# Reordering the tail of an attention step: spread transposes, next-input transposes, copies and context product

## What was changed

Three orders are changed, with no instruction added, removed or resized. On TensorE the spread transposes go behind values block 2 and score block 1, and the transposes of the next input go ahead of score block 2. On ScalarE the copy of the spread transposes goes behind the exponentials of block 0, and the copy of the next input's transposes goes ahead of the exponentials of block 1. On VectorE the context product goes behind biased block 2. The waits of each helper are the same as before.

```diff
 # ScalarE, step()
                     pT_evac(i - 1, 2)
                     pT_evac(i - 1, 3)
+                if front:
+                    exp(i, u, 0)
                 if back:
                     r_evac(i - 1)
-                if front:
-                    exp(i, u, 0)
                 if late:
                     x2T_evac(i - 2)
+                if nxt:
+                    x1T_evac(i + 1)
                 if front:
                     exp(i, u, 1)
-                if nxt:
-                    x1T_evac(i + 1)
                 if front:
                     v_evac(i)
 # TensorE, step()
                 if back:
                     context(i - 1, 1 - u, 3)
-                    spread_sums(i - 1)
                     values(i - 1, 2)
                 if front:
                     scores(i, 1)
                 if back:
+                    spread_sums(i - 1)
                     values(i - 1, 3)
                 if late:
                     turn_xn2(i - 2, batch)
+                if nxt:
+                    turn_x(i + 1)
                 if front:
                     scores(i, 2)
-                if nxt:
-                    turn_x(i + 1)
                 if front:
                     scores(i, 3)
 # VectorE, step()
                 if gate is not None:
                     gates(gate)
+                if front:
+                    biased(i, u, 2)
                 if back:
                     normalise(i - 1)
                 if front:
-                    biased(i, u, 2)
                     biased(i, u, 3)
```

## The computation

```python
h = tok(x)                                   # softmax over 4 groups, weighted sum -> (16, 128, 256)
y = layernorm(h)
q, k, v = heads(y @ Wq.T), heads(y @ Wk.T), heads(y @ Wv.T)      # 16 heads of 16
scores = einsum('bhqd,bhkd->bhqk', q, k) * 16 ** -0.5 + position_bias
ctx = einsum('bhqk,bhkd->bhqd', softmax(scores), v)
h = h + merge(ctx) @ Wo.T
y = layernorm(h)
g = top2(softmax(y @ Wg + bg)), normalised to sum 1
h = h + einsum('bte,bted->btd', g, gelu(y @ W1 + b1) @ W2 + b2)
```

## Baseline

| | before |
|---|---|
| time, median of 3 runs | 598.87 us (595.17 to 598.93) |
| profiled execution, its time / span | 598.07 us / 596.0 us |
| PE busy | 509.7 us (86%) |
| PEld busy (weight loads) | 417.1 us (70%) |
| DVE busy | 250.2 us (42%) |
| ACT busy | 271.6 us (46%) |
| POOL busy | 223.4 us (37%) |
| mean granted TensorE clock | 0.953 |

### One profiled run, no edit

How to read it: one execution, slowest core, us unless ns; L and a number is a source line. 1 busy time by engine, 2 the same in 40 slices (tenths; PEclk the granted TensorE clock), 3 DMA queues, 4 the chain that set the end, 5 groups by cost and what they waited for, 6 DMA issues and landing times.

```text
span 596.0 us, 12723 instructions
## 1 busy us (share of the span) xinstructions
PE 509.7 (86%) x3490; PEld 417.1 (70%) x3491; DVE 250.2 (42%) x1076; ACT 271.6 (46%) x1003; POOL 223.4 (37%) x198
## 2 busy tenths in 40 slices
PE   1325888999999999994699999999999999999980
PEld 1213466656766665562699998999999999999970
DVE  1568766778787877864112231111111111111110
ACT  1011886887788778775124333333333333333310
POOL 2279302222256336343223266333333333333221
PEclk9778988999999999997799999999999999999996
DMA  8952000221203021325656666566666666666614
GB/s 246 311 178 71 2 19 19 90 75 34 90 20 90 18 89 36 90 62 164 206 182 177 178 176 178 168 183 174 182 177 176 177 176 176 177 178 181 178 18 150
DMA packets 50853, 78.51 MB, mean 132 GB/s; under 512 B 10384, under 2 KB 39328, under 8 KB 50624
## 3 DMA queue, kind: packets, MB, share of 16 engines
q1 hardware_dynamic: 39104, 66.28, 34.4%
q0 software_dynamic: 8592, 10.58, 10.5%
q10 hardware_dynamic: 3120, 1.23, 0.9%
HBM read 68.27 MB, written 11.90 MB: 135 GB/s over the span
## 4 chain that ended last, share of the span: by engine, by line
PE 46%; issue 28%; POOL 15%; DMA 6%; DVE 1%; ACTq 1%; ACT 1%; POOLq 0%; SPq 0%; DVEq 0%
PE psVO L954 21%; PE psS L942 11%; PE psP L942 11%; POOL fold L446 5%; POOL meta_dram L413 4%; POOL kbd L256 3%; DMA fold<-xn_dram,sel 2%; POOL rstd L404 2%; DMA xw<-in_x 2%; PE psQK L930 2%; DMA rel_dram<-prob 1%; DMA sum_dram<-fold,sel 1%; ACT prob L590 0%; DMA meta_dram<-meta,pos 0%; PE psQK L773 0%
## 5 line engine op out<-in xcount | busy, mean ns | idle before, releaser
L954 PE MATMUL psVO<-xw,prob 128*128 x624 | 142.0, 381 | 0.8 <-DVE fold L1313 0.8
L954 PEld LDWEIGHTS psVO<-xw,prob 128*128 128x128 f32 x624 | 115.5, 190 | 16.0 <-issue 1.2
L491 POOL DMA_INDIRECT sum_dram<-fold,sel x39 | 62.1, 1592 | 167.5 <-DMA sel<-meta_dram 123.2
L590 ACT ACTIVATE prob<-prob,smin 128x128 f32<-128x128 f32 x256 | 99.5, 394 | 13.3 <-DVE smin L1094 11.5
L678 ACT ACTIVATE prob<-psS,b1T 128x128 f32<-128x128 f32 x160 | 45.6, 369 | 104.0 <-PE psS L942 103.7
L678 ACT ACTIVATE prob<-psP,b1T 128x128 f32<-128x128 f32 x152 | 43.3, 373 | 85.8 <-PE psP L942 85.8
L404 POOL TENSOR_TENSOR rstd<-ve,minus_half 128x1 f32<-128x1 f32 x32 | 31.8, 993 | 129.0 <-DVE ve L1055 129.0
L942 PEld LDWEIGHTS psS<-fold,w1c 128*128 128x128 f32 x640 | 76.3, 196 | 1.9 <-DVE fold L1308 1.0
L942 PE MATMUL psS<-fold,w1c 128*128 128x128 f32 x640 | 76.9, 280 | 0.6 <-DVE fold L1308 0.6
L796 PE MATMUL psS<-kbd,qkT 128*128 128x512 f32 x128 | 70.1, 632 | 6.5 <-DVE smin L1094 4.6
L942 PEld LDWEIGHTS psP<-fold,w1c 128*128 128x128 f32 x608 | 70.7, 192 | 3.0 <-DVE fold L1308 2.1
(11 more groups left out here) (161 smaller groups left out, 564.9 us busy)
## 6 DMA issues: line engine op xcount, KB each, us to landing
w1c<-in_L_ffn_W SPq DMA_DIRECT2D x39, 1024.0 KB
xw<-in_x SPq DMA_DIRECT2D x16, 512.0 KB, 9.3
xw<-in_L_ffn_W SPq DMA_DIRECT2D x8, 1024.0 KB, 6.2
sum_dram<-h_all SPq DMA_DIRECT2D x17, 128.0 KB
xn_dram<-xn SPq DMA_DIRECT2D x16, 128.0 KB, 1.8
out<-sum_dram SPq DMA_DIRECT2D x4, 512.0 KB, 5.7
kbd<-rel_dram ACTq DMA_DIRECT2D x4, 256.0 KB, 9.4
relb<-in_L_ffn_b SPq DMA_DIRECT2D x1, 1024.0 KB, 7.1
```

Of the source, the lines that this page charges most:

```text
L491: pool.indirect_dma_start(out=sum_dram.ap()[0:EARLY_B * S if j < EARLY else N_TOK + P, :], out_offset=bass.IndirectOffsetOnAxis(ap=row_no[ ...
L590: i = act.activation(blk, blk, ACT.Exp, bias=smin[:, k:k + 1], scale=-1.0, accum_out=ssum[:, k:k + 1])
L954: i = pe.matmul(psVO[:, 0:D], hT[u][:, c * P:(c + 1) * P], xw2[:, bass.ds(e * (HC * D) + c * D, D)], start=(c == 0), stop=(c == HC - 1))
```

## Forecast, written ahead of the run

No engine was taken as saturated; VectorE's in-order step tail and the chained copies and score blocks set the period. 0.85 us in 14 steps, 12 us, less about 1 us in step 15, gives 11 us: 610 us, between 602 and 616.

## Timing with the edit

Slower: a run takes 2.5% more time than it did.

| | before | after |
|---|---|---|
| time, median of 10 runs each | 598.47 us (595.17 to 599.83) | 613.53 us (612.09 to 614.45) |
| ratio, 95% interval | | 1.0254 (1.0236 to 1.0272) |
| profiled execution, its time / span | 598.07 / 596.0 us | 616.18 / 614.2 us |
| PE busy | 509.7 us | 519.9 us |
| DVE busy | 250.2 us | 250.2 us |

The kernel became 15.1 us slower (613.53 less 598.47). VectorE's busy time is the same to the tenth, so on VectorE the time came in as waits.

What follows compares the result with a forecast made beforehand.

Steps and rivals of the forecast that it cites:

- Score block 1 comes sooner: On TensorE, score block 1 issues about 1.1 us sooner, removing VectorE's 1.25 us wait; at most 1.25 us a step.
- Block 2 comes later: Score block 2 reaches VectorE near 187.35 instead of 186.51, 0.84 us later, behind ScalarE's copy and the next input's transposes.
- The context product lengthens the tail: On VectorE, the 0.42 us product now follows block 2; less 0.15 us idle, the step's tail ends about 1.1 us later.
- The period: Each of the 14 steps with both a previous and a next image grows by 0.85 us, 12 us in all.
- a wait on the value projection: VectorE's wait for the value projection, 3.9 us over 11 steps, absorbs about 0.25 us of the later tail.
- A term was too large: ScalarE: ScalarE carries the copy in its dense stretch and moves by 0.6 to 1 us.
- The 1 us given back at the end: Step 15, which has no next image, gives back about 1 us.
- The rival: TensorE and ScalarE, not VectorE's tail, set the period; 0.6 us a step saved, 590 us; chance of faster 0.08.

Runs made afterwards that it cites:

- the version with TensorE's gap filled: The changed kernel with the two transposes of the second norm's output made five times over on TensorE, ahead of the next input's transposes; 612.02 us, ratio 1.0249.

## Looking back

### Why the prediction was right

The forecast was a slowdown to 610 us, between 602 and 616, and 613.53 us was measured. The main cause is the one it named, a pair of moves that fit badly together. ScalarE's copy of the spread transposes was put behind the exponentials of block 0, and TensorE's transposes of the next input, which wait for that copy, were put ahead of score block 2. With the copy alone put back, the kernel took 592.68 us, where the kernel before took 597.33 us on the same chip. With the transposes alone put back behind score block 2 (and their own copy with them), it took 596.77 us. So each half is harmless or useful without the other. The pair alone, put into the kernel before, cost 7.7 us (605.01 us against 597.33 us). The rest of the 15.1 us comes from the context product and from TensorE's clock, as the steps below show.

- **Score block 1 comes sooner, and that gain is swallowed.** The forecast was about 1.1 us sooner. Against the start of block 0, biased block 1 moved from 2.17 us (182.75 to 184.92) to 1.15 us (193.65 to 194.80), 1.0 us sooner. VectorE then stood 2.60 us ahead of block 2. Steps at full clock last the same, within 0.01 us, in the version with everything but the product's move and in the one with the pair alone, which leaves the spread transposes where they were. So nothing of the gain reached the end of the step.
- **Block 2 comes later.** The forecast put it 0.84 us later by the copy and the transposes ahead of it (the terms as written add up to 0.87 us). Measured from block 0 it moved from 3.76 us to 4.67 us, 0.91 us.
- **The context product lengthens the tail.** It had stood in the wait for a score block and was moved behind block 2. It was counted as 0.42 us less 0.15 us, 0.27 us. Two steps at the same full clock are 0.32 us shorter with the product alone put back (14.28 to 13.96 us, for one of them). The whole tail, from block 0 to the gate logits, grew from 5.69 us (182.75 to 188.44) to 6.70 us, 1.0 us where 1.1 was forecast.
- **The period.** The forecast left 0.85 us a step after a wait on the value projection had absorbed some. In the version with TensorE's gap filled, where the clock stays full, twelve steps took 170.87 us against 160.68 us before: 0.85 us each. That the two agree to the hundredth is in part luck, as the tail grew by less than forecast and the wait on the projection absorbed less, too: it fell from 3.9 to 1.5 us in total in the changed kernel, some 0.2 us a step. The same twelve steps took 167.46 us with the pair alone and 177.53 us in the changed kernel. So of the 16.9 us that they grew by, 6.8 us are the pair's, 3.4 us come with the product's move, and 6.7 us are the clock's.
- **A term was missing: the clock.** The forecast had no term for TensorE's clock. In the changed kernel's profiled execution it fell to half in five of twelve steps. Those were 0.95 to 1.67 us longer than the same steps with the gap filled and the clock full, 6.6 us together. With the 10.2 us that the twelve steps grew by at full clock (170.87 less 160.68) they make up most of the 18.1 us between the profiled executions (616.18 less 598.07). That the low clock reaches the total is borne out by two other versions. The one with everything but the product's move and the one with the pair alone differ, in these twelve steps, by three half-clock stretches worth 4.5 us; their profiled executions differ by 5.4 us (610.68 and 605.24) and their medians by 6.0 us (610.98 and 605.01). How much of the 15.1 us between the medians of the changed kernel and the one before is the clock stays open: the version with the gap filled took 612.02 us in all, but is slower elsewhere.
- **A term was too large: ScalarE.** It was to move by 0.6 to 1 us. The first exponentials of block 2 moved from 5.71 us to 6.14 us after block 0 (188.46 and 199.79), 0.43 us. It does not matter: with the next input's copy alone put back behind the exponentials of block 1, they began at 5.72 us, and the kernel took 613.57 us.
- **The 1 us given back at the end did not come.** The last step with scores, which has no next image, was to be shorter. From the fourteenth store of xn2 to the first expert transposes took 22.42 us before (262.89 to 285.31) and 22.73 us after (281.68 to 304.41).
- **The rival fell.** It had TensorE and ScalarE setting the period, with 590 us. A kernel near that exists, 592.68 us, with the copy ahead of the exponentials; with the copy behind them VectorE's tail grew by 1.0 us.

TensorE's wait of 21.4 us for the copy is not in itself the price. With only the pair of moves on the kernel before, that wait was 7.2 us over 13 steps, and another 12.9 us stood ahead of the spread transposes. With the full change less the move of the context product, the wait for the copy was 20.1 us. Yet the steps at full clock last the same (13.83 us in both, for one of them). What sets them is the chain from exponentials to copy, transposes and score block 2. TensorE only arrives at it earlier or later.

The wait that ties the pair together is a guard on a whole PSUM bank: the transposes go to the half of psQK that the copy does not read. The Trainium skill, PSUM — Partial Sum Buffer, section "PSUM bank collisions raise a hardware error", says that accesses of two engines at the same time collide by bank and quadrant of partitions, whatever the address. No run here shows a collision: in the changed kernel's step shown above the transposes start at 196.86, behind the copy's end (196.27 and 0.35 us), and no version leaves the wait out.

### What to carry to other kernels

Before an instruction is moved ahead, look up what it waits for and where that now stands in the other engine's order; two moves that are each free can form a chain across engines when made together. The same set of moves with the small copy (0.37 us) kept ahead of the four exponentials was a gain of 0.8% (592.68 against 597.33 us). And an instruction that fills a wait is free only as long as it stays in that wait.

### What the runs showed of the hardware that was not expected

The clock fell to half inside a pipeline whose TensorE is busy some 88% of these steps (156.55 of 177.53 us). The timeline of the changed kernel shows TensorE's waits ahead of the transposes where the clock was about to fall, and one where it was not:

```profile
151.60 0.52 PE L753 MATMUL psQK<-ident,xn 128*128 128x128 f32 x2 [2.43 <-ACT rT L565]
...
181.76 0.41 PE L753 MATMUL psQK<-ident,xn 128*128 128x128 f32 x2 [1.91 <-ACT rT L565]
...
211.65 0.41 PE L753 MATMUL psQK<-ident,xn 128*128 128x128 f32 x2 [2.43 <-ACT rT L565]
```

The first two were followed within 0.8 us by the half-clock stretches near 151 and 182 us, the third by none, nor was a wait of 1.72 us near 136 us followed by one. Why waits of the same length differ in this is not shown. All five stretches began within 1.3 us of the end of such a wait, of 1.72 to 2.43 us. With the pair alone these waits were 1.02 us at most, with the gap filled 1.55 us at most, and in these steps the clock stayed full in both. With the pair alone TensorE waits no less in sum, but in two places of the step: 12.9 us for the spread reciprocals and 7.2 us for the copy. Moving the spread transposes made one wait of the two, 20.1 us for the copy alone, and there the half-clock stretches appear: three with the product put back, and some also with the next input's copy put back. So it was the move meant to save time that, together with the pair, brought the low clock. In the stretches TensorE's work takes longer: from 182.01 us on, score blocks 2 and 3 took 3.15 us together, with the clock falling some 0.5 us into them, against 1.88 us at the full clock.

```profile
182.01 3.15 PE L796 MATMUL psS<-kbd,qkT 128*128 128x512 f32 x4
```

The Trainium skill, TensorE: Matmul & The Clock Gate, Part 1, gives 1.2 and 2.4 GHz as the two states of this clock. The traces agree: 0.50 and 1.00 are the levels seen, and values between come from windows that hold both.
